# Sequences stage: the engines' loops hold four periods a round in place of two

## The chip, the cores and the metric

The kernel runs on one core of one Trainium2 chip. Its time is the device time of one execution in microseconds (us); the median of three runs is given. One further execution was profiled, and all rows of the trace below are from that one.

## The reference, cut to what matters

32 images of 224 x 224 x 3 are turned into 196 patch embeddings each, 77 text tokens are appended (273 tokens of 192 features), and then a block with linear attention and a gated feed-forward part, and a mixture of 8 experts, are applied:

```python
h = _L0_tok_ref(x, L0_tok_W, L0_tok_b)            # shifted patch embedding, (32, 196, 192)
h = jnp.concatenate([h, txt], axis=1)             # (32, 273, 192)
h = h + _L0_attn_ref(_layernorm(h, axis=-1), ...) # one sequence after the other: no work is shared between them
h = h + _L0_ffn_ref(_layernorm(h, axis=-1), ...)  # top 2 of 8 experts for each token
```

Inside `_L0_attn_ref`: RMS norm, a latent of 128, queries, keys and values of 12 heads of 16, a rotary embedding, ELU features, a decayed cumulative sum of key-value products, normalisation, projection with a gate, then a feed-forward part of 512 hidden units.

## The kernel before, in words

The program has three stages, each a block in which every engine has its own instruction stream: `patches` (embedding), `sequences` (attention, feed-forward part, and the dispatch of tokens to experts) and `experts` (53 tasks of 384 rows). The engines are kept in order by semaphores alone: an instruction waits until a semaphore has reached a value.

The change is in `sequences` (L372). There are B = 32 sequences of 273 tokens, held as three chunks of 91 rows. The work on one sequence is cut into four stages: Front (norm, latent, queries, keys, features), Attention (states, scores, values), Back (projection, feed-forward part) and Tail (norm, routing, scatter). A **period** does Front of sequence m, Attention of m - 1, Back of m - 2 and Tail of m - 3, so all engines always work on four sequences. There are B + 3 = 35 periods, m = 0 to 34.

`periods` (L485) calls an engine's own `period` function in order: the first FIRST = 3 are written out, then a loop of the hardware (`eng.Fori`, L493) runs LOOPS = 14 rounds of two periods, then the last four are written out. `Seq` (L479) holds the number of a sequence as a register expression (`i * 2 + m`), its lane (one of two buffers) and `half`, how often that lane has been used. Every wait on a semaphore compares with a value worked out from the number (`waiter`, L475). All five engines call `periods`: SyncE at L533, VectorE at L885, ScalarE at L1055, GpSimd at L1142, TensorE at the end of its own block.

The order of TensorE's work in a period is written out by hand: the states of Attention (L1210), the first scores (L1223), the transposes of att or of rows (L1154), the second scores (L1223, which wait for VectorE's masks of the first, L732), the projection (L1160), values (L1240, L1237) and so on, to the up products (L1274) of Back, the transposes of the features (L1196) and the down products (L1281, L1285). VectorE begins its period with the norm statistics of Tail (`norm_in`, L793: `stats`, L564) and ends it with the statistics of the next sequence's Front and Back's `residual` (L775: L779, L780). ScalarE begins with the squares of att (L987) and the copy of the transposes (L992); GpSimd with `root` (L1086) and `rank` (L1091); SyncE ends with the store of a sequence and a wait for it (L529 to L532).

Of the kernel before, what the change touches and what calls it, by code (L numbers as in the profile page):

```python
# [6 lines left out]
B, IMG, P16, CIN, D = 32, 224, 16, 3, 192  # L7
# [364 lines left out]
def sequences(nc, mem, I, out):  # L372
# [4 lines left out]

    FIRST, LOOPS = 3, (B - 4) // 2  # L380
    assert B % 2 == 0 and B >= 6
    SCALE_MEAN = float(D) ** -0.5
    LP = L + CW - CH

# [1 line left out]
    with ExitStack() as ctx:  # L386
# [92 lines left out]
        class Seq:  # L479


            def __init__(self, i, m):
                self.n, self.lane, self.half = i * 2 + m, m % 2, i + m // 2

        def periods(eng, period):  # L485


            def stages(i, m):
                return [Seq(i, m - d) for d in range(4)] + [Seq(i, m + 1)]
            for m in range(FIRST):  # L490
                f, a, b, t, after = stages(0, m)
                period(f, a if m > 0 else None, b if m > 1 else None, None, after)
            with eng.Fori(0, LOOPS) as i:  # L493
                for u in range(2):
                    period(*stages(i, FIRST + u))
            for m in range(FIRST + 2 * LOOPS, B + 3):
                f, a, b, t, after = stages(0, m)
                period(f if m < B else None, a if m - 1 < B else None, b if m - 2 < B else None, t, after if m + 1 < B else None)

# [2 lines left out]
        def _(sp):  # L502
# [15 lines left out]
            def period(f, a, b, t, after):  # L518
# [8 lines left out]
                if b:  # L527
# [3 lines left out]
                    sp.wait_ge(st_h[b.lane], b.half * 16 + 16)  # L531
                    sp.sem_inc(h2_free, 1)  # L532
            periods(sp, period)  # L533
            sp.wait_ge(table_ready, 1)
            for e in range(E):
# [10 lines left out]
        def _(dve):  # L546
# [296 lines left out]
            def period(f_, a_, b_, t_, after):  # L843
# [38 lines left out]
                if b:  # L882
                    b.residual()
            dve.wait_ge(cleared, 3)
            periods(dve, period)  # L885

            dve.wait_ge(rk_read, B)
# [25 lines left out]
        def _(act):  # L913
# [100 lines left out]
            def period(f_, a_, b_, t_, after):  # L1014
# [37 lines left out]
                if f:  # L1052
                    f.gate()
                    f.qk_t()
            periods(act, period)  # L1055


# [565 lines left out]
def program(nc, I, out):  # L1623

    with ExitStack() as ctx:
        mem = Memory(nc, ctx)
        patches(nc, mem, I)
        sequences(nc, mem, I, out)
        experts(nc, mem, I, out)
# [23 lines left out]
```

## Time and profile before

| what | value |
|---|---|
| median of three runs | 2371.04 us (2366.2 to 2375.33) |
| the profiled execution's own time | 2371.64 us |
| span of its trace | 2369.8 us |
| mean granted clock of TensorE | 0.898 |
| TensorE's matmuls busy | 2133.8 us, 90% of the span |
| VectorE busy | 1374.4 us, 58% |
| ScalarE busy | 1113.4 us, 47% |
| GpSimd busy | 749.4 us, 32% |

The span runs from the first to the last instruction; the time of an execution has a little more around it. PE is TensorE's matmuls, PEld its weight loads, DVE VectorE, ACT ScalarE, POOL GpSimd, SP SyncE. The granted clock is the share of TensorE's full clock of 2.4 GHz that it was given. "L1223" is line 1223 of the kernel. In a view of waits or a timeline, "<-" names what ended an engine's idle time; "issue" means that it waited for nothing that the profile shows. Instructions on registers, branches and semaphores are not counted as busy.

### The profile page before, as it was taken

How to read it: one execution, taken by the hardware profiler on the slowest of the kernel's cores; microseconds unless marked ns; L12 is line 12 of the kernel's file. 1: busy time of each engine (PE TensorE's matmuls, PEld its weight loads, DVE VectorE, ACT ScalarE, POOL GpSimd, SP SyncE). 2: the span in 40 equal slices, each digit the busy share in tenths (PEclk: the TensorE clock that was granted, in tenths of full speed). 3: DMA queues.
4: the chain of work that ended last, by engine and by line, in shares of the span. 5: the costliest groups of instructions: out<-in, count | busy, mean ns of one | idle time of the engine just before them, and what ended most of it. 6: DMA issues, size and time to landing. Idle time of an engine off the chain costs nothing. (4 is left out here: it accounts for less than half of the span.)

```text
span 2369.8 us, 47088 instructions
## 1 busy us (share of the span) xinstructions
PE 2133.8 (90%) x15392; PEld 1829.5 (77%) x15392; DVE 1374.4 (58%) x4675; ACT 1113.4 (47%) x2542; POOL 749.4 (32%) x702
## 2 busy tenths in 40 slices
PE   4897699899999989999999999999479999999998
PEld 4885477777777777777777777777379999999998
DVE  4222557767676676778677676686334444444443
ACT  3553445545445454555445444454145454545442
POOL 4100013323223332334323332333224444444444
PEclk9998679989788798999888798799689999999999
DMA  9852101000000000101000000001278777777775
GB/s 230 170 125 53 27 12 30 26 22 27 20 22 27 24 22 22 29 22 32 21 21 26 23 22 23 28 22 30 66 177 184 184 183 183 184 185 185 185 186 105
DMA packets 211701, 187.41 MB, mean 79 GB/s; under 512 B 52533, under 2 KB 192793, under 8 KB 211545
## 3 DMA queue, kind: packets, MB, share of 16 engines
q1 hardware_dynamic: 179480, 157.11, 24.9%
q0 software_dynamic: 32112, 29.23, 8.1%
q14 instruction: 85, 0.69, 0.1%
q8 instruction: 24, 0.39, 0.1%
HBM read 140.31 MB, written 48.09 MB: 80 GB/s over the span
## 5 line engine op out<-in xcount | busy, mean ns | idle before, releaser
L1562 POOL DMA_INDIRECT out<-task_out,task_ids x159 | 265.0, 1667 | 392.3 <-DVE task_out L1495 335.6
L1116 POOL DMA_INDIRECT dispatched<-rows,dest x192 | 220.8, 1150 | 352.9 <-DVE rows L838 294.2
L1604 PE MATMUL psum<-task_w,task_hidden 128*128 128x192 f32 x1908 | 318.9, 326 | 0.5 <-DVE task_out L1493 0.5
L1604 PEld LDWEIGHTS psum<-task_w,task_hidden 128*128 128x128 f32 x1908 | 308.9, 190 | 0.8 <-issue 0.8
L1274 PE MATMUL psum<-back_t,w 96*128 96x273 f32 x1024 | 249.4, 396 | 0.0
L1274 PEld LDWEIGHTS psum<-back_t,w 96*128 96x128 f32 x1024 | 194.8, 191 | 49.3 <-issue 11.3
L1531 ACT ACTIVATE task_hidden<-psum,task_b 128x384 f32<-128x384 f32 x318 | 183.4, 580 | 81.7 <-PE psum L1593 80.1
L1521 ACT ACTIVATE task_w_hi<-task_w 128x768 fp32r<-128x768 f32 x106 | 83.8, 838 | 248.9 <-DMA task_b<-expert_b 248.9
L1223 PE MATMUL psum<-qk_feat_t 32*91 32x96 f32 x2304 | 168.8, 287 | 23.2 <-DVE scores L732 23.2
L1223 PEld LDWEIGHTS psum<-qk_feat_t 32*91 32x91 f32 x2304 | 151.0, 183 | 37.9 <-DVE scores L732 25.7
L992 ACT ACTIVATE back_t<-psum 96x546 f32<-96x546 f32 x64 | 39.8, 622 | 270.6 <-PE psum L1154 270.6
L732 DVE TENSOR_TENSOR scores<-psum,cst 91x273 f32<-91x273 f32 x384 | 147.8, 432 | 15.5 <-PE psum L1223 15.5
L352 PE MATMUL psum<-w_class,pixels_t 128*128 128x192 f32 (+1 forms) x840 | 140.9, 334 | 11.9 <-DVE pixels_t L255 11.8
L1493 DVE TENSOR_TENSOR task_out<-psum,task_b 128x192 f32<-128x192 f32 x159 | 56.8, 357 | 147.6 <-PE psum L1604 147.6
L1478 DVE TENSOR_TENSOR task_x_t_lo<-psum,task_x_t_hi 128x384 fp32r<-128x384 f32 x53 | 29.6, 558 | 191.3 <-ACT task_x_t_hi L1526 191.2
L352 PEld LDWEIGHTS psum<-w_class,pixels_t 128*128 128x128 f32 (+1 forms) x840 | 116.0, 163 | 25.7 <-issue 12.1
L1196 PE MATMUL psum<-cst,qk_feat 91*128 91x91 f32 x576 | 68.0, 257 | 72.3 <-DVE qk_feat L705 47.1
L1079 POOL TENSOR_TENSOR v_ext<-v,gate_tmp 91x576 f32<-91x576 f32 x32 | 37.3, 1164 | 290.6 <-DVE gate_tmp L699 290.6
L1196 PEld LDWEIGHTS psum<-cst,qk_feat 91*128 91x128 f32 x576 | 51.7, 146 | 95.8 <-DVE qk_feat L705 83.3
L1593 PE MATMUL psum<-task_x_t_hi,task_w_hi 128*128 128x384 f32 x318 | 115.4, 363 | 8.6 <-DVE task_x_t_tail L1481 8.6
L978 ACT ACTIVATE att_sum_t<-psum 128x273 f32<-128x273 f32 x96 | 37.8, 393 | 177.2 <-PE psum L1240 177.2
L1086 POOL TENSOR_TENSOR rstd<-mean_square,minus_half 91x3 f32<-91x3 f32 x64 | 55.4, 866 | 203.0 <-ACT squares L987 197.4
(213 smaller groups left out, 4914.3 us busy)
## 6 DMA issues: line engine op xcount, KB each, us to landing
task_w<-in_ffn_w SPq DMA_DIRECT2D x53, 576.0 KB, 4.1
task_w<-in_ffn_w SPq DMA_DIRECT2D x53, 384.0 KB, 4.5
task_w<-in_ffn_w SPq DMA_DIRECT2D x106, 192.0 KB, 4.5
pixels<-in_x SPq DMA_DIRECT2D x28, 672.0 KB, 11.6
task_rows<-dispatched SPq DMA_DIRECT2D x53, 288.0 KB, 3.3
h<-tokens SPq DMA_DIRECT2D x34, 204.8 KB
h_again<-tokens SPq DMA_DIRECT2D x34, 204.8 KB
out<-h SPq DMA_DIRECT2D x32, 204.8 KB
```

What stands on the lines that cost most here:

```text
L352: last = nc.tensor.matmul(bank[r0:r1, 0:D], xt[:, u % 2, hh, c * 128 + r0:c * 128 + r1], wv[:, hh, rowclass[hh], col, c * D:(c + 1) * D], ...
L732: V.tensor_tensor(sm[:, q % 2, r, :].rearrange("p (g t) -> p g t", g=GR), bank[SC[r]][0:CH, 0:GR * CW].rearrange("p (g t) -> p g t", g=GR) ...
L1116: PO.indirect_dma_start(out=mem.xs, out_offset=bass.IndirectOffsetOnAxis(ap=di[:, t.lane, q, j:j + 1], axis=0), in_=row[:, t.lane, j, q, : ...
L1196: last = TR(bank[QT[q] + kk][:, g * CH:(g + 1) * CH], qf[:, h0:h0 + 4, :].rearrange("p h d -> p (h d)"), ident)
L1223: last = MM(bank[SC[r]][0:CH, g * CW:(g + 1) * CW], qt[32 * r:32 * r + 32, 1, g, q * CH:(q + 1) * CH], qt[32 * r:32 * r + 32, 0, g, q * CH ...
L1274: last = MM(bank[FB[m] + j][:, 0:L], w12[:, kk, j, m * 128:(m + 1) * 128], xb[:, kk, :], start=(kk == 0), stop=(kk == 1))
L1493: V.tensor_tensor(ys[:, p, q, :], DOWN[q % 2][:, 0:D], b2[:, p, :], ALU.add).then_inc(y_add, 1)
L1521: nc.scalar.activation(w1s[0][:, p, kk, :], w1[:, p, kk, :], ACT.Copy).then_inc(w1_hi, 1)
L1531: nc.scalar.activation(hid[:, p, m, :], UP[m % 4][:, 0:T], ACT.Gelu, bias=b1[:, p, m:m + 1]).then_inc(gelu, 1)
L1562: nc.gpsimd.indirect_dma_start(out=out, out_offset=bass.IndirectOffsetOnAxis(ap=ids[:, u % 4, q:q + 1], axis=0), in_=ys[:, p, q, :], in_of ...
L1593: last = MM(UP[m % 4][:, 0:T], w1s[w][:, p, kk, m * 128:(m + 1) * 128], xts[x][:, p, :], start=(n == 0), stop=(n == len(parts) - 1))
L1604: last = MM(DOWN[q % 2][:, 0:D], hid[:, p, m, q * 128:(q + 1) * 128], w2[:, p, m, :], start=(m == 0), stop=(m == NM - 1))
```

## The change

The loop of each engine in `sequences` runs half as many rounds, and its body holds four periods in place of two. What is computed, the order of the periods and the number of written-out periods ahead (3) and behind (4) stay.

```diff
-    FIRST, LOOPS = 3, (B - 4) // 2
-    assert B % 2 == 0 and B >= 6
+    FIRST, LOOPS = 3, (B - 4) // 4
+    assert B % 4 == 0 and B >= 8
...
-                self.n, self.lane, self.half = i * 2 + m, m % 2, i + m // 2
+                self.n, self.lane, self.half = i * 4 + m, m % 2, i * 2 + m // 2
...
             with eng.Fori(0, LOOPS) as i:
-                for u in range(2):
+                for u in range(4):
                     period(*stages(i, FIRST + u))
-            for m in range(FIRST + 2 * LOOPS, B + 3):
+            for m in range(FIRST + 4 * LOOPS, B + 3):
```

## Rows read from the trace of the kernel before

**Rows 1.** The page: span and granted clock by slices.

```profile
span 2369.8 us, 47088 instructions
...
PEclk9998679989788798999888798799689999999999
```

**Rows 2.** Windows by stage: the loop's first round, its other thirteen, the period behind.

```profile
core 0: us, PE busy (x) PEld busy (x) DVE busy (x) ACT busy (x) POOL busy (x), PEclk, DMA share, GB/s
348.32:426.15 77.83, 72.73 (x653) 57.94 (x651) 63.24 (x242) 43.52 (x119) 28.88 (x33) 1.00 0.10 29
426.15:1589.43 1163.28, 1079.39 (x8451) 852.35 (x8450) 828.67 (x3146) 570.93 (x1535) 366.09 (x417) 0.87 0.08 24
1589.43:1628.28 38.85, 36.37 (x327) 28.98 (x326) 30.16 (x112) 21.76 (x60) 12.81 (x16) 1.00 0.10 29
```

**Rows 3.** Windows by period in the loop: from 426.15 us on, same columns.

```profile
426.15:468.86 42.71, 38.42 (x327) 30.38 (x326) 31.50 (x121) 21.76 (x60) 15.91 (x17) 0.96 0.09 25
468.86:507.77 38.91, 36.35 (x327) 28.97 (x326) 31.61 (x121) 21.75 (x60) 13.11 (x17) 1.00 0.10 28
507.77:560.84 53.07, 49.36 (x327) 38.53 (x326) 32.37 (x121) 22.34 (x60) 13.76 (x17) 0.71 0.07 20
...
968.22:1011.76 43.54, 39.27 (x327) 31.29 (x325) 31.82 (x121) 21.76 (x60) 15.92 (x17) 0.92 0.09 25
...
1132.47:1181.87 49.40, 45.41 (x326) 36.12 (x325) 31.91 (x121) 21.75 (x60) 15.93 (x17) 0.79 0.07 22
...
1220.79:1274.13 53.34, 49.42 (x326) 38.61 (x325) 32.36 (x121) 22.33 (x60) 13.84 (x17) 0.71 0.07 20
```

**Rows 4.** Timeline across a back-edge (start us, us; then the engine's idle time).

```profile
599.91 2.17 PE L1210 MATMUL psum<-v_ext,qk_feat 91*128 91x128 f32 x18
...
600.68 0.34 DVE L780 TENSOR_TENSOR h<-h_plus_x,psum 91x192 f32<-91x192 f32 x1
...
601.26 0.85 POOL L1086 TENSOR_TENSOR rstd<-mean_square,minus_half 91x3 f32<-91x3 f32 x1 [0.30 <-issue]
...
603.23 0.88 DVE L564 BATCH_NORM_STATS2 bn<-h 91x6 f32<-91x192 f32 x3 [2.21 <-issue]
...
603.40 0.68 PE L1154 MATMUL psum<-cst,att 91*96 91x91 f32 x6
604.11 0.62 ACT L992 ACTIVATE back_t<-psum 96x546 f32<-96x546 f32 x1 [4.30 <-PE psum L1154]
...
604.85 0.85 POOL L1091 TENSOR_TENSOR rstd<-var_eps,minus_half 91x3 f32<-91x3 f32 x1 [2.73 <-DVE var_eps L797]
...
605.78 2.54 PE L1223 MATMUL psum<-qk_feat_t 32*91 32x96 f32 x24 [1.70 <-DVE scores L732]
```

**Rows 5.** Timeline inside a round, one period later.

```profile
653.81 0.34 DVE L780 TENSOR_TENSOR h<-h_plus_x,psum 91x192 f32<-91x192 f32 x1
...
654.19 0.87 DVE L564 BATCH_NORM_STATS2 bn<-h 91x6 f32<-91x192 f32 x3
...
657.14 1.47 PE L1223 MATMUL psum<-qk_feat_t 32*91 32x96 f32 x24
```

**Rows 6.** Waits from 340 to 1600 us: total us, times, longest us.

```profile
DVE bn L564 <- issue: 29.8, 13, 2.5
...
PE psum L1223 <- DVE scores L732: 23.2, 13, 2.0
```

**Rows 7.** Windows within the period of 53.13 us, columns of rows 2.

```profile
599.75:604.90 5.15, 4.33 (x50) 3.92 (x48) 2.30 (x10) 0.85 (x3) 2.04 (x4) 1.00 0.16 44
604.90:635.60 30.70, 29.68 (x197) 22.80 (x198) 14.88 (x54) 9.01 (x25) 4.54 (x7) 0.50 0.05 14
```

**Rows 8.** DMA queues from 424 to 1594 us, the only row of instructions: packets, MB, share.

```profile
q14 instruction: 65, 0.53, 0.2%
```

**Rows 9.** DMA queues from 340 to 424 us, the loop's first round.

```profile
q8 instruction: 6, 0.10, 0.5%
q14 instruction: 5, 0.04, 0.2%
```

## The prediction

> **What bounds the kernel now.** I first read the page: one execution of 2369.8 us, TensorE (PE) busy most of it, with a granted clock that is often below full in the middle third [rows 1]. The profiled execution's own time is 2371.64 us, 1.84 us more than its span and 0.6 us above the median of the three runs (2371.04), so sums against it can be read as sums against the median. Then I cut the span by stages. The loop that the change rewrites begins at 348.32 us and is left at 1589.43 us. Its first round, two periods long, takes 77.83 us at full clock; the other thirteen take 1163.28 us, 89.5 us each, at a mean clock of 0.87; the first period behind the loop takes 38.85 us, again at full clock [rows 2].
>
> Next I cut the loop period by period, at the first weight load of the 18 state products of L1210, which open TensorE's period. A round's second period always takes 38.91 or 38.92 us, at clock 1.00. Its first, in each of the rounds 2 to 14, is longer: 42.71 to 43.54 us in three, 49.40 in one, 53.07 to 53.34 in the other nine, and the longer it is the lower its mean clock [rows 3]. The periods do the same work (327 matmuls as recorded, 121 VectorE instructions), so the surplus belongs to the back-edge, the jump from a round's end to its head. Together: 26 periods of 38.91 us are 1011.66 us; 1163.28 - 1011.66 = 151.6 us; over 13 back-edges that is **11.66 us for one**. Three things are to be seen in it.
>
> First, VectorE (DVE) stands still. At the round's head its L564 starts 2.21 us late with nothing to wait for; inside a round the same instruction starts 0.38 us behind the start of L780, here 2.55 us behind [rows 4, 5]. The view of waits has this gap exactly 13 times, 29.8 us in all [rows 6]. Second, TensorE feels it: its second batch of score products (L1223) waits 1.70 us for VectorE's masks, where inside a round it has no such wait; 13 times, 23.2 us [rows 4 to 6]. Third, the clock: the granted clock falls from full (2.4 GHz) to half (1.2 GHz) at 604.90 us, within TensorE's gap from 604.08 to 605.78 us, and stays there for 30.7 us [rows 7]. In the period at 426.15 us mean clock 0.96 over 42.71 us means only some 3.4 us at half speed; in the one of 49.40 us it is 0.79, some 21 us [rows 3]. Going from 42.71 to 53.07 us for 27.3 us more of half clock (30.7 against 3.4) prices half clock at 10.36 / 27.3 = 0.38 us per us, and leaves 42.71 - 38.91 - 0.38 x 3.4 = 2.5 us for the bare stall.
>
> The cause of the gap: between 424 and 1594 us queue q14 moves 65 blocks of instructions of some 8 KB, five for each of 13 back-edges, and q8 none [rows 8]; in the first round q8 moves 6 larger ones, of some 16 KB (0.10 MB) [rows 9]. So an engine of q14, by the gap VectorE, fetches its loop's code anew in each round and finds the head missing after the jump; the engine of q8, TensorE, keeps its two periods in place.
>
> **The change, part by part.** LOOPS goes from 14 to 7 and the body from two periods to four; 3 periods are peeled ahead and 4 behind as before, so the 35 periods and their instructions stay. (a) Back-edges go from 13 to 6. Seven go, 7 x 11.66 = **81.6 us**. What is late next at those places is nothing: each becomes an ordinary period start, as the fourteen second periods have it at 38.91 us. Bounds from the rows: each of the six that stay may cost 3.8 us (6 x 3.8 = 22.8, a gain of 128.8) or 14.4 (86.6, a gain of 65.0). I take the mean, because a longer round meets the clock's changes at other moments and I can't tell how often it falls for long.
> (b) The counters' and jump's own instructions halve, and i x 2 in a semaphore's value becomes i x 4: the same number of register instructions in a period. GpSimd shows what a jump costs when no code is missing: behind it GpSimd idles for 0.30 us before L1086 [rows 4]. Cost nothing; if all 7 were exposed it would be a gain of 2 us.
> (c) VectorE's code comes in steadily, as now; six misses remain, in the 11.66.
> (d) **TensorE's code.** A round now holds 653 matmuls and 651 weight loads [rows 2], some 1,300 instructions; it will hold 2,600. Nothing in the trace shows whether that stays in place. If it does not, TensorE misses at each of six back-edges. Its price is at least nothing, and at most VectorE's gap, 2.5 us at its longest in the waits, plus about 0.6 us for a block of 16 KB instead of 8 (0.5% of 16 engines over 84 us for six is 1.1 us each, 0.2% for five is 0.5 [rows 9]): 3.1 us. Where it falls: the products of the last down projection and then L1210. L1210, L1223 and L1154 run until 604.08 us, and TensorE then idles until 605.78 for VectorE [rows 4]. So the first 1.70 us of a late start are free as long as VectorE is late itself; at most 1.4 us each would show, 6 x 1.4 = 8.4 us. TensorE's queue also still holds work when its sequencer jumps, so I take 0.
> The Trainium skill ("Runtime: NRT & Kernel Launch", Instruction fetch mechanics) has 2048 instructions as TensorE's store, a quarter of that for most others, and a taken branch out of the resident window as a forced fetch. By that rule TensorE, within its store now, would miss after the change; the trace agrees for VectorE and for TensorE's silence on q8, and no row shows a round over 2048. The sum would be up to 8.4 us less gain.
> (e) Streaming TensorE's longer body: in the first round, when its code was fetched for the first time (q8's 6 blocks), two periods took 77.83 us at clock 1.00 [rows 2, 9], the same 38.91 each. So fetching in line costs 0.
> (f) ScalarE and GpSimd may now miss too. ScalarE idles 4.30 us before L992 and GpSimd 2.73 us before L1091 right behind the jump [rows 4]; a gap of 2.5 us fits into both. Without that cover it would delay the transposes of att by up to 2.5 us each. SyncE jumps behind its wait for the last store (L531), and its next load waits for GpSimd's L1106, deep in the next period. Nothing for all three.
>
> Sum: 2371.64 - 81.6 = **2290.0 us**.
>
> **The rivals.** One: the clock mostly stays up. A missing TensorE head splits its one gap of 1.70 us into two short ones, or the new rounds meet luckier moments, as three back-edges do now. Then six cost 2.5 to 5 us each: 2220.0 without any back-edge (2371.64 - 151.6), plus 15 to 30, 2235 to 2250. Against: ten of thirteen fell for 20 us or more. 14%.
> Two: TensorE's miss shows and the fall is always long: 6 x (14.4 + 1.4 to 3.1) = 95 to 105 us, 2315 to 2325. For it: a miss at a jump is what VectorE has; against it: the 1.70 us of cover. 11%. By the fetch rule of the Trainium skill's page named in (d) the miss itself would be certain.
> Three: the clock falls by a rhythm of its own, every 92 us or so, not because of the jump; then only the bare stall of 2.5 us goes seven times, 17.5 us: 2354. Against it, rounds 2, 8 and 9 take 82 us and no second period ever fell. 4%.
> Four, the other side: a body that TensorE can't keep makes it wait at every block, not only at the jump. Six blocks for the first round's two periods are 12 for four, 84 in seven rounds, and TensorE has no slack in the dense part. It would need 81.6 / 84 = 0.97 us at each to cancel the gain; at VectorE's 2.5 us each it is 210 us, so 2290 + 210 = 2500. Against it speaks (e). 3%.
> Five: no effect at all, if the compiler laid out the rounds otherwise or the falls move into the period starts that have no jump: 2371. 1%.
>
> **How the numbers follow.** My forecast's own cases, from all six long (2307) to half of them short (2220.0 + 3 x 4 + 3 x 14.4 = 2275), have 67%. Range 2240 to 2320: its low end takes in the dearer two thirds of rival one (9 of its 14%), its high end six long falls with TensorE's bound of 8.4 us (2315) and half of rival two (5 of 11%). Left out are some 5 + 6 + 4 + 3 + 1 = 19%. A difference under 0.5% (12 us) can't be told from none on this kernel. Faster by more: all but rivals four and five, 96%; same 1%; slower 3%.
>
> **What would show it.** In the changed profile: in a cut by periods, six long ones, every fourth, and 38.91 elsewhere; VectorE's issue gap before L564 6 times, some 14 us; TensorE's wait for scores 6 times; mean clock over the loop up from 0.87 to about 0.93. q8 with some 80 blocks in the loop would show (d), none that TensorE kept all; if TensorE misses, L1210 starts a round over 1 us behind L1285 while L1223's wait shrinks. Long periods over 55 us would show rival two, six under 44 us rival one, half clock in second or third periods rival three or five, and ordinary periods above 39 us rival four. A time outside 2240 to 2320 makes the price of a back-edge wrong; above 2360 the whole reading.

## The result and the profile after

The changed kernel takes 2260.16 us (median of four runs, 2257.7 to 2265.32), the kernel before on the same chip 2373.18 us. The ratio is 0.960, with a 95% interval of 0.955 to 0.965: 4.0% faster, by some 113 us. Here and below a ratio and its interval leave out the runs that took over 1.5% longer than the fastest of their kernel, so a ratio is not always the quotient of the two medians. The prediction said 2290.0 us and 2240 to 2320.

The profiled execution took 2265.32 us, 106.3 us less than the one of before. The page of the changed kernel, its span, granted clock by slices and instruction queues:

```profile
span 2263.5 us, 46836 instructions
...
PEclk9999569998999999999979979998599999999999
...
q8 instruction: 101, 1.65, 0.3%
q14 instruction: 71, 0.58, 0.1%
```

The clock strip, which was under 9 in most slices of the middle [rows 1], now has dips in a few. The same stages as in [rows 2], by windows of the changed kernel: the 28 looped periods, and the first one behind them (columns as in rows 2).

```profile
347.71:1481.67 1133.96, 1054.09 (x9102) 837.82 (x9100) 884.19 (x3388) 609.86 (x1653) 375.82 (x449) 0.97 0.10 28
1481.67:1520.51 38.84, 36.36 (x326) 28.96 (x325) 30.13 (x112) 21.78 (x60) 12.77 (x16) 1.00 0.10 29
```

The 28 looped periods took 77.83 + 1163.28 = 1241.1 us before and take 1134.0 now: 107.1 us less, so the whole gain lies in the loop. At 38.91 us a period they would take 1089.5 us. The surplus has gone from 151.6 to 44.5 us: 13 jumps (the prediction's back-edges, with missing code behind them) at 11.66 us, now six at 7.4.

The cut by periods, at L1210's first weight load as in [rows 3]:

```profile
347.71:386.62 38.91, 36.35 (x326) 28.96 (x325) 31.62 (x121) 21.77 (x60) 15.70 (x17) 1.00 0.10 28
...
464.46:505.39 40.93, 36.88 (x327) 29.17 (x326) 32.28 (x123) 21.85 (x60) 14.55 (x19) 1.00 0.10 28
505.39:553.18 47.79, 45.34 (x325) 35.98 (x325) 31.02 (x119) 21.71 (x59) 11.70 (x15) 0.79 0.09 23
...
631.01:671.74 40.73, 36.88 (x328) 29.17 (x326) 32.27 (x123) 21.86 (x60) 14.39 (x19) 1.00 0.10 28
671.74:711.17 39.43, 36.67 (x324) 29.20 (x325) 30.70 (x119) 21.71 (x59) 11.86 (x15) 1.00 0.10 28
711.17:750.09 38.92, 36.36 (x328) 28.97 (x326) 31.59 (x121) 21.78 (x60) 13.15 (x17) 1.00 0.10 29
...
1106.94:1147.66 40.72, 36.87 (x327) 29.16 (x325) 32.27 (x123) 21.85 (x60) 14.39 (x19) 1.00 0.10 28
1147.66:1196.80 49.14, 46.96 (x325) 37.16 (x326) 31.11 (x119) 21.71 (x59) 14.43 (x15) 0.76 0.08 23
```

Two things differ from [rows 3]. A jump now lengthens two periods: the one that ends with it, to between 40.7 and 41.1 us, since TensorE's next L1210 comes late, and the one behind it. And at the jump near 671 us the second is 39.43 us at clock 1.00: the clock did not fall at all, and the two together cost 80.16 - 77.83 = 2.3 us. The jump near 989 us is like it (2.5 us). That had not happened at any of the 13 jumps before. At the other four the clock fell, for 3.4, 20.5 and twice 23.9 us, never for 30.7.

The timeline of the changed kernel across the first such jump, beside [rows 4]:

```profile
502.43 1.46 PE L1285 MATMUL psum<-w,ffn_hidden 128*91 128x192 f32 x8
...
504.50 0.34 DVE L780 TENSOR_TENSOR h<-h_plus_x,psum 91x192 f32<-91x192 f32 x1
...
505.39 2.27 PE L1210 MATMUL psum<-v_ext,qk_feat 91*128 91x128 f32 x18 [1.50 <-issue]
507.37 0.88 DVE L564 BATCH_NORM_STATS2 bn<-h 91x6 f32<-91x192 f32 x3 [2.53 <-issue]
...
507.59 1.46 PE L1223 MATMUL psum<-qk_feat_t 32*91 32x96 f32 x24
...
508.98 0.68 PE L1154 MATMUL psum<-cst,att 91*96 91x91 f32 x6
...
509.92 1.77 PE L1223 MATMUL psum<-qk_feat_t 32*91 32x96 f32 x24 [0.26 <-DVE scores L732]
```

TensorE stood for 1.50 us before L1210 with nothing to wait for, and its wait for VectorE's masks shrank from 1.70 to 0.26 us. The idle time has moved ahead of the dense L1210 instead of lying between two batches of small products. The waits of the loop say the same of the others (total us, times, longest us; the wait for the masks is long enough to be listed at five of the six):

```profile
DVE bn L564 <- issue: 14.2, 6, 2.5
...
PE psum L1210 <- issue: 8.4, 6, 1.6
...
PE psum L1223 <- DVE scores L732: 1.2, 5, 0.3
```

And the DMA queues of the changed kernel from 424 to 1490 us, against [rows 8], where q8 has no row:

```profile
q8 instruction: 78, 1.28, 0.5%
q14 instruction: 52, 0.43, 0.1%
```

TensorE now fetches its code in every round, and misses its head at every jump.

### The profile page after: what moved, and what is told of

Same layout as the page of the kernel before. It is cut to its first block and busy times, and to the rows that moved or that the text cites. A ratio compares the mean times of both kernels' runs of the same rounds, so it can differ in the third digit from the quotient of the medians.

```text
span 2263.5 us, 46836 instructions
## 1 busy us (share of the span) xinstructions
PE 2037.3 (90%) x15392; PEld 1758.7 (78%) x15392; DVE 1366.7 (60%) x4675; ACT 1109.2 (49%) x2542; POOL 730.3 (32%) x702
## 5 line engine op out<-in xcount | busy, mean ns | idle before, releaser
L1116 POOL DMA_INDIRECT dispatched<-rows,dest x192 | 201.8, 1051 | 311.0 <-DVE rows L838 252.2
L1223 PE MATMUL psum<-qk_feat_t 32*91 32x96 f32 x2304 | 153.4, 265 | 1.2 <-DVE scores L732 1.2
L352 PE MATMUL psum<-w_class,pixels_t 128*128 128x192 f32 (+1 forms) x840 | 141.5, 335 | 11.7 <-DVE pixels_t L255 11.7
L732 DVE TENSOR_TENSOR scores<-psum,cst 91x273 f32<-91x273 f32 x384 | 142.9, 429 | 10.7 <-PE psum L1223 10.6
L1223 PEld LDWEIGHTS psum<-qk_feat_t 32*91 32x91 f32 x2304 | 136.8, 163 | 14.4 <-DVE scores L732 2.1
L996 ACT ACTIVATE silu_h<-psum 128x273 f32<-128x273 f32 x128 | 51.1, 399 | 138.8 <-PE psum L1274 138.5
L1471 DVE TENSOR_TENSOR task_w_lo<-task_w,task_w_hi 128x768 fp32r<-128x768 f32 x106 | 96.9, 955 | 29.2 <-ACT task_w_hi L1521 27.1
## 6 DMA issues: line engine op xcount, KB each, us to landing
pixels<-in_x SPq DMA_DIRECT2D x28, 672.0 KB, 11.6
```

Of the source, the lines that this page charges most:

```text
L352: last = nc.tensor.matmul(bank[r0:r1, 0:D], xt[:, u % 2, hh, c * 128 + r0:c * 128 + r1], wv[:, hh, rowclass[hh], col, c * D:(c + 1) * D], ...
L732: V.tensor_tensor(sm[:, q % 2, r, :].rearrange("p (g t) -> p g t", g=GR), bank[SC[r]][0:CH, 0:GR * CW].rearrange("p (g t) -> p g t", g=GR) ...
L1116: PO.indirect_dma_start(out=mem.xs, out_offset=bass.IndirectOffsetOnAxis(ap=di[:, t.lane, q, j:j + 1], axis=0), in_=row[:, t.lane, j, q, : ...
L1223: last = MM(bank[SC[r]][0:CH, g * CW:(g + 1) * CW], qt[32 * r:32 * r + 32, 1, g, q * CH:(q + 1) * CH], qt[32 * r:32 * r + 32, 0, g, q * CH ...
L1471: V.tensor_tensor(w1s[1][:, p, kk, :], w1[:, p, kk, :], w1s[0][:, p, kk, :].bitcast(f32), ALU.subtract).then_inc(w1_lo, 1)
```

## The experiments

The prediction's rival one had named the question: why do the six jumps that stay cost less than those before? Theory A: TensorE's own late start, a by-product of its missing code, rearranges its idle time so that the clock falls less often. Theory B: a round of four periods only meets the clock's changes at other moments. To tell them apart, `periods` was given the number of periods that each engine's loop holds, one by one; the engines stay in step by semaphores, so any mix is a valid program:

```diff
+    HELD = {'sp': 2, 'dve': 4, 'act': 2, 'pool': 2, 'pe': 2}
...
-                self.n, self.lane, self.half = i * 2 + m, m % 2, i + m // 2
+                self.n, self.lane, self.half = i * held + m, m % 2, i * (held // 2) + m // 2
...
+            if held == LOOPED:
+                for u in range(LOOPED):
+                    period(*stages(0, FIRST + u))
+            else:
+                with eng.Fori(0, LOOPED // held) as i:
+                    for u in range(held):
+                        period(*stages(i, FIRST + u))
...
-            periods(dve, period)
+            periods(dve, period, HELD['dve'])
```

The added lines move line numbers by 5: L564 is L569 in the experiments, L1210 L1215, L1223 L1228. The kernel before differed more from run to run beside the experiments than in its first three runs: medians of 2351.64, 2351.96 and 2364.95 us, single runs from 2321 to 2379. So kernels are best compared within one group of runs. Experiments 1 to 4 are one group, on one chip; 5 to 8 are a second, on another; 9 and 10 a third.

**1. Only VectorE's loop holds four** (`dve` 4, the others 2).

> VectorE's loop alone holds four periods; the other four engines keep two, as before. VectorE then misses its code 6 times in place of 13, and TensorE (1,300 instructions a round) never. Theory A (in the changed kernel TensorE's own late start fills part of the idle stretch behind a jump, so the clock falls less often): without TensorE's miss each of the six jumps costs what one cost before, 11.7 us, 2220 + 6 x 11.7 = 2290 us, and the clock falls at every one of the six. Theory B (the clock falls less often because a round of four periods meets its changes at other moments, whatever TensorE does): six jumps at 7.4 us as in the changed kernel, about 2264 us. If ScalarE's, GpSimd's or SyncE's loops had a part in the gain, it would be over 2310 us.

Measured: 2273.58 us (2270.32 to 2290.43), ratio 0.975 (0.965 to 0.985) to the kernel before. The clock fell at all six jumps, as A has it, but for only 6.8 us at four of them; the time lay between the two theories, so the run was repeated beside the changed kernel (5 and 6).

**2. VectorE's 28 periods written out** (`dve` 28, the others 2).

> VectorE's 28 looped periods are written out; the other four engines keep rounds of two and 13 jumps. If the whole price of a jump comes from VectorE's missing code, no period of the loop is over 39.5 us, the clock never falls between 350 and 1430 us, and the time is 2372 - 152 = 2220 us. If TensorE's, ScalarE's or GpSimd's jumps cost something too (0.3 us each, 13 times), up to 2224 us. If the clock fell by a rhythm of its own, falls of 20 to 31 us would stay, 2320 us or more.

Measured: 2221.81 us (2221.22 to 2223.29), ratio 0.951 (0.942 to 0.960). The loop by windows, and q14's row between 424 and 1430 us:

```profile
347.20:1436.97 1089.77, 1018.26 (x9101) 811.40 (x9100) 883.66 (x3388) 609.39 (x1653) 406.57 (x449) 1.00 0.10 27
```

```profile
q14 instruction: 27, 0.22, 0.1%
```

28 periods at 38.91 us are 1089.5; the loop takes 1089.8, at clock 1.00 throughout, though the four other engines still jump 13 times. The whole price of a jump before was VectorE's missing code and what followed from it, the clock above all. It is also faster than the changed kernel, by 35 to 38 us of medians from different groups.

**3. TensorE starts late, without missing code.** The kernel before, with a wait at the head of TensorE's rounds:

```diff
+                if head:
+                    t.wait(h2_done)
                 if a:
                     a.state(0)
```

> The kernel before (two periods a round on all engines), but TensorE waits at the head of each round for VectorE's residual (L780, ready 1.3 us after TensorE would begin L1210). It mimics TensorE's late start without any missing code. Theory A: of 13 jumps only some half let the clock fall for long, 7.4 us each, 2220 + 13 x 7.4 = 2316 us (2290 to 2340). Theory B: no gain, the delay adds 0 to 1.3 us a jump, 2371 to 2388 us.

Measured: 2324.24 us (2299.85 to 2338.73, ten runs), ratio 0.993 (0.987 to 0.999). An added wait made the kernel a little faster: by 27 us of the medians, by less than 1% in the ratio. Its timeline across a jump has TensorE's idle time ahead of L1215, as in the changed kernel:

```profile
607.18 2.27 PE L1215 MATMUL psum<-v_ext,qk_feat 91*128 91x128 f32 x18 [1.19 <-DVE h L785]
...
609.42 0.87 DVE L569 BATCH_NORM_STATS2 bn<-h 91x6 f32<-91x192 f32 x3 [2.48 <-issue]
...
611.96 1.77 PE L1228 MATMUL psum<-qk_feat_t 32*91 32x96 f32 x24 [0.52 <-DVE scores L737]
```

and its periods, at the jumps before 607 and 687 us, one without a fall and one with:

```profile
566.75:607.17 40.42, 36.68 (x327) 28.97 (x325) 32.43 (x123) 21.82 (x60) 14.31 (x18) 1.00 0.09 26
607.17:646.92 39.75, 36.67 (x325) 29.22 (x325) 30.69 (x119) 21.68 (x59) 14.72 (x15) 1.00 0.10 27
646.92:687.39 40.47, 36.69 (x327) 28.97 (x325) 32.44 (x123) 21.82 (x60) 14.31 (x18) 1.00 0.09 26
687.39:736.89 49.50, 46.97 (x324) 37.19 (x325) 31.20 (x119) 21.69 (x59) 14.66 (x15) 0.76 0.08 22
```

The clock fell at 8 of 13 jumps in place of all 13, for 20 to 27 us. The loop's surplus in this profile is 103 us, 7.9 a jump. Over all its runs the price is (2324.2 - 2221.8) / 13 = 7.9 us too. That is A's mark; B allowed no gain.

**4. All five engines' 28 periods written out.**

> All five engines have the 28 periods written out, no loop in this stage. No jump, no missing head: 2220 us. TensorE then fetches some 80 blocks in line, as the changed kernel does; if fetching in line cost something, the ordinary periods would be over 38.9 us and the time above 2225 us.

Measured: 2218.15 us (2218.09 to 2218.86), ratio 0.949 (0.940 to 0.958), 3.7 us below experiment 2 and the best of all. TensorE's code coming in line costs nothing (rival four). The four runs lie within 0.8 us of each other, those of the kernel before within 58: most of the scatter was in the clock's falls, since the mean granted clock of those runs goes with their time, from 0.925 in the fastest (2321 us) to 0.895 in the slowest (2379 us).

**5 and 6. The changed kernel and experiment 1 again, in one group of runs.**

> The changed kernel once more, on the chip and beside the runs of the three that follow: 2260 us (2257 to 2266) as before, with six jumps at 7.4 us each, clock falls at three or four of them. It is the yardstick for the next one: Theory A has the kernel that follows slower than this by over 8 us, theory B equal.

> The kernel in which VectorE's loop alone holds four periods, again, beside the changed kernel on one chip. Theory A (TensorE's own miss at a jump spares clock falls): the clock falls at all six jumps, and the time is 8 to 20 us above the changed kernel's. Theory B (only the moment of a jump counts): the two are within 4 us.

Measured, beside 2351.96 us for the kernel before: the changed kernel 2256.7 us (2250.26 to 2277.35), ratio 0.960 (0.955 to 0.965); VectorE's loop alone 2281.83 us (2272.9 to 2295.17), ratio 0.971 (0.966 to 0.976). The intervals do not touch, and the medians are 25 us apart, over A's 8 to 20 and far from B's 4. The two profiled executions differ by less, 2266.1 and 2272.9 us. In the changed kernel's, the clock fell at two of the six jumps, where three or four were expected, but also once with no jump, for 27.3 us in the period at 949.86 us, which took 52.07 us. The second kernel's waits:

```profile
DVE bn L569 <- issue: 13.6, 6, 2.4
...
PE psum L1228 <- DVE scores L737: 10.5, 6, 1.9
```

and three of its periods: a long fall, an ordinary period, a short fall.

```profile
503.14:556.26 53.12, 49.36 (x327) 38.55 (x325) 32.39 (x121) 22.36 (x60) 13.76 (x17) 0.71 0.07 20
556.26:595.18 38.92, 36.36 (x328) 28.98 (x327) 31.61 (x121) 21.78 (x60) 13.07 (x17) 1.00 0.10 27
...
673.21:716.90 43.69, 39.44 (x327) 31.29 (x326) 31.85 (x121) 21.78 (x60) 15.90 (x17) 0.92 0.08 25
```

VectorE misses six times as in the changed kernel; but TensorE, whose code stays in place, again waits 1.75 us at each, and the clock fell at all six.

**7. Only TensorE's loop holds four** (`pe` 4).

> TensorE's loop alone holds four periods, the others two: VectorE misses its code 13 times, and at six of these jumps TensorE misses too. Theory A: the six jumps with both misses cost 7.4 us, the seven with VectorE's alone 10 to 11.7: 2220 + 44 + 70 to 82 = 2334 to 2346 us, some 15 to 25 below the kernel before. Theory B: no gain, within 8 us of the kernel before. A miss of TensorE that is not covered by VectorE's: slower by 6 x 1 to 2 us.

Measured: 2308.0 us (2303.54 to 2327.45), ratio 0.983 (0.976 to 0.989). Adding six misses of code on TensorE, and taking none from VectorE, made the kernel 44 us faster by the medians. That is more than A's 15 to 25. In its profile the clock fell at all seven jumps with VectorE's miss alone and at three of the six with both; but the seven cost 7.4 us each here instead of 10 to 11.7, since four of their falls lasted 6.8 us or less. What decides how long a fall lasts is left open by both theories.

**8. TensorE's miss alone** (`dve` 28, `pe` 4).

> VectorE's 28 periods written out, TensorE's loop of four, the others of two: TensorE's miss alone, six times, with no gap of VectorE. TensorE starts L1210 1.4 us late at each of six jumps (the wait seen in the changed kernel). If that is passed on in full: 2222 + 6 x 1.4 = 2230 us. If the clock falls because of it as it does behind VectorE's gap, 6 x 5 to 10 us more: 2260 to 2290. If it is covered: 2222.

Measured: 2235.37 us (2231.28 to 2256.05), ratio 0.953 (0.947 to 0.960). The waits:

```profile
PEld psum L1215 <- issue: 10.1, 6, 2.0
PE psum L1215 <- issue: 8.2, 6, 1.7
```

In the profile the clock never fell in the loop, and the six jumps cost 10.1 us together, 1.7 each, in full and a little more than the 1.4 us of gap. By the medians, which are of two groups, it is 13.6 us over experiment 2, 2.3 a jump: nearest to the case of a delay passed on in full (2230), and over it. The slowest run, 2256 us, had a mean clock of 0.948 where the other three had 0.960 or 0.961, so the clock can fall behind this gap too, or behind an ordinary start.

**9. Late start and fewer misses without TensorE's missing code** (`dve` 4, with the wait of experiment 3).

> VectorE's loop alone holds four periods, and TensorE, in rounds of two that stay in place, waits for VectorE's residual at the head of each round (13 times: at 6 VectorE misses its code as well, at 7 it does not). If a late start of TensorE, whatever its reason, is what spares clock falls: falls at three or four of the six jumps of VectorE, none at the seven others; 6 x 5.8 to 7.4 us, and at the seven others the bare delay of about 1.5 us each: 2222 + 35 to 44 + 10 = 2267 to 2277 us. If the spared falls come from the missing code itself (other moments, other fetches): falls at all six, 10 us each and 1.5 us at thirteen, over 2290 us.

Measured: 2281.09 us (2266.87 to 2298.96), ratio 0.977 (0.964 to 0.990). The time is inconclusive: the median lies between the two expectations, and the profiled run (2266.87 us) is its fastest. In that profile the clock fell at two of the six jumps of VectorE, as with TensorE's miss, where the second reading asked for all six; at none of the other round heads, where TensorE waits alone; and once behind the start of another period, at 793 us.

**10. TensorE's and VectorE's loops alone hold four.**

> TensorE's and VectorE's loops hold four periods, those of ScalarE, GpSimd and SyncE two. If only TensorE's and VectorE's loops matter: the changed kernel's time, 2250 to 2277 us, median near 2258. If the other three had a part, 5 us or more above it.

Measured: 2260.69 us (2252.38 to 2267.07), ratio 0.965 (0.953 to 0.976). The changed kernel's time: ScalarE's, GpSimd's and SyncE's loops have no part in the gain.

## Why the prediction was right, and where it was off

**The place and the sign** were right. The gain is in the loop and nowhere else, and with VectorE's 28 periods written out (experiment 2) the time is 2221.8 us where the prediction had put "without any back-edge" at 2220.0.

**(a), the seven jumps that go.** 7 x 11.66 = 81.6 us was right for the profile it was read from. The price of a jump varies from group to group: for the kernel before it is (2373.2 - 2221.8) / 13 = 11.6 us in the first runs and (2351.6 - 2221.8) / 13 = 10.0 beside the experiments, or 9.3 by the runs there that the ratio counts (median 2342.8). VectorE's loop alone at four gives (2273.6 - 2221.8) / 6 = 8.6 in experiment 1 and (2281.8 - 2221.8) / 6 = 10.0 in experiment 6. So the seven are worth 65 to 82 us, and no run shows that the price depends on the length of VectorE's round.

**(a), the six that stay, is the term that was mis-sized.** They were taken at 11.66 us as before. They cost 7.4 us each in the profile (44.5 / 6) and (2256.7 - 2221.8) / 6 = 5.8 by the medians of experiments 5 and 2. 6 x (11.66 - 7.4) = 25.6 us is the whole distance between the sum and the profiled run: 2371.6 - 81.6 - 25.6 = 2264.4, measured 2265.3. The prediction gave as its reason for the mean that it could not tell how often the clock falls for long. Its bounds, 3.8 to 14.4 for each, held the mean but not every jump: two cost 2.3 and 2.5 us, since the clock did not fall there, a case that the rows of before did not have.

**Why they are cheaper** is rival one's mechanism ("a missing TensorE head splits its one gap"), in part: it got 14% for 2235 to 2250, and the time fell short of it. The counts from the profiles: where VectorE misses and TensorE does not start late, the clock fell at 32 of 32 jumps (13 before, 6 and 6 in experiments 1 and 6, 7 in experiment 7). Where TensorE starts late as well, it fell at 21 of 43 (4 of 6 in the changed kernel, 2 of 6 in experiment 5, 2 of 6 in 10, 3 of 6 in 7, 8 of 13 in 3, 2 of 6 in 9), and never for 30.7 us. That the late start does it, and not the missing code, is what experiments 3 and 9 show by their counts, with TensorE's code in place; the time of experiment 3 agrees, by under 1%, and that of experiment 9 does not decide. The count also goes with what is left of TensorE's wait for the masks, before the second scores: with no wait over 0.15 us there, 4 falls at 11 jumps; 0.17 to 0.30 us, 8 at 19; 0.36 to 0.52, 9 at 13; 1.69 and more, 32 at 32. No experiment changed that wait by itself, so it stays untested whether the place of the idle time matters or that it is cut in two. Theory B is not needed for the difference between experiments 5 and 6, but the moment of a jump may have a part: with TensorE's code in place and VectorE's round of four, 7 of the 12 falls (experiments 1 and 6) lasted 6.8 us, in the kernel before 3 of 13 lasted 6.8 or less. Which moments give short falls stays open.

**(b)** Nothing for the jumps themselves: right. Writing everything out, experiment 4, gains 3.7 us more than experiment 2, with periods of 38.85 us in place of 38.91, the only sign of the register instructions.

**(c)** six gaps of VectorE, 14.2 us in all, "some 14" said the prediction.

**(d), TensorE's code.** q8 moved 78 blocks where "some 80" would show the miss, and L1210 stood 1.4 us (8.4 / 6) at each jump. The bound of 3.1 us for the miss was too low: TensorE's branch back to the head, 0.2 us in the trace of before, lasts 3.3 to 3.7 us in that of the changed kernel. Only 1.4 us of it show as idle time, so the step's other number, 1.70 us of cover, was enough. The direct cost was right at 0: the jump near 671 us, without a fall, costs 2.3 us, against the 2.5 us of VectorE's bare stall. The cover of 1.70 us was real, and experiment 8, without it, pays 1.7 us a jump. What the step missed is that a covered stall can still do something, here something good. The Trainium skill's figure of 2048 instructions for TensorE ("Runtime: NRT & Kernel Launch", Instruction fetch mechanics) decided rightly which side of its store each body would lie on: some 1,300 stay, some 2,600 don't. The Trainium skill's figure for most other engines in the same section, 512, does not explain VectorE, though the prediction says that the trace agrees for it: the trace of before holds 394 VectorE instructions a round, those on registers and semaphores included (242 of them in [rows 2]), fewer than 512, and yet VectorE missed at all 13 jumps. Why it does not keep them stays open.

**(e)** Code in line costs nothing: right, experiment 4. **(f)** Nothing for ScalarE, GpSimd and SyncE: right, experiment 10.

Rival two (TensorE's miss shows and every fall is long, 2315 to 2325) fell by the changed profile, where two jumps had no fall and none a fall of 30.7 us; three (a rhythm of the clock's own, 2354) by experiment 2; four (a wait at every block, 2500) by experiment 4; five (no effect) by the result. Of the marks for the changed profile, the mean clock of the loop is 0.97, not 0.93, since it was at half for 72 us in all, where the 13 jumps before had 311; the surplus shows in two periods of a round instead of one, because L1210, where the cut is made, is itself late.

## What to carry to other kernels

Price a loop's jump on each engine by itself: cut the loop at one instruction, compare a round's first period with the others, and look for a gap with no releaser at the round's head and for instruction blocks on the DMA queues. Here one engine of five, VectorE, paid for all; writing out its periods alone took 5% off, where four periods a round on every engine took 4%. And where a short stall drags the clock down, look at where it stands and whether it is in one piece, not only at its length.

## What was not expected of the hardware

A miss of code on TensorE, the busiest engine, of which 1.4 us showed as idle time, made the kernel faster (experiment 7, 2308 against 2352 us, ratio 0.983), and so, by under 1%, did a wait put there by hand (experiment 3, ratio 0.993). Idle time of 1.7 to 2.0 us between two batches of products that use 32 rows each (L1223, where L1210 uses 91) was followed by a fall of the granted clock to half at every jump, 3.7 to 4.5 us behind the end of the VectorE instruction before its gap in experiments 1 and 6. With idle time of 1.2 to 1.8 us ahead of the dense L1210 in its place, and at most 0.5 us left between the two batches, it fell at about half of the jumps, 5.9 to 7.2 us behind the same instruction in the changed kernel. In three profiles with TensorE late (experiments 5, 9 and 10) the clock also fell once behind an ordinary period start, for 24 to 27 us, which it never did in the loop of the kernel before. VectorE fetched its code in blocks of 8 KB and TensorE in blocks of 16 KB, and a miss of the first held its engine for 2.2 to 2.5 us, one of the second its branch for 3.3 to 3.7 us.
